# The front of mixture one: slot rows copied out in pairs by ScalarE, second half turned amid the logits

**Trace summary.** The page is one execution under the profiler, slowest core; times in us unless marked ns, Lnnn a source line. Parts: engine busy times, 40 slices in busy tenths (PEclk is TensorE's granted clock), DMA queues, the critical chain, the costliest instruction groups (busy, mean ns, idle before and its releaser), DMA issues.

```text
span 130.4 us, 2227 instructions; the slowest of 8 cores (128.7 to 130.4 us)
## 1 busy us (share of the span) xinstructions
PE 118.3 (91%) x829; PEld 83.6 (64%) x829; DVE 78.9 (61%) x218; ACT 72.3 (55%) x168; POOL 15.8 (12%) x28
## 2 busy tenths in 40 slices
PE   6968999999998799699999999899997989979992
PEld 2316688533986554579733899389983657468992
DVE  0187778299625665389689825664525896648321
ACT  3025496855550415788695770178682548158960
POOL 0068000000001402700000001230005000200000
PEclk9999999999999999999999999999999999999999
DMA  3999999999999800059700000000000000000001
GB/s 86 222 299 326 330 313 335 360 315 367 318 349 330 290 28 0 0 188 302 319 0 0 0 5 0 5 0 5 0 3 0 0 5 0 5 5 0 0 0 40
DMA packets 2748, 16.79 MB, mean 129 GB/s; under 512 B 304, under 2 KB 816, under 8 KB 2096
## 3 DMA queue, kind: packets, MB, share of 16 engines
q1 hardware_dynamic: 2160, 13.60, 32.2%
q0 software_dynamic: 144, 2.62, 5.7%
q10 hardware_dynamic: 432, 0.40, 1.0%
HBM read 16.49 MB, written 0.13 MB: 127 GB/s over the span
## 4 chain that ended last, share of the span: by engine, by line
PE 66%; DVE 13%; ACT 9%; DMA 4%; POOL 3%; issue 3%; POOLq 0%; DVEq 0%; ACTq 0%
PE ps L569 13%; PE ps L447 11%; PE ps L341 9%; PE ps L475 6%; PE ps L413 5%; PE ps L487 5%; DMA gate_up<-in_slot_embeds 4%; PE ps L389 3%; ACT gate_up L693 3%; PE ps L609 3%; PE ps L595 3%; ACT silu_out L823 2%; PE ps L433 1%; DVE slot_stat L933 1%; PE ps L347 1%
## 5 line engine op out<-in xcount | busy, mean ns | idle before, releaser
L347 PE MATMUL ps<-zeros 128*128 128x512 bf16 x66 | 18.5, 414 | 2.0 <-DVE zeros L986 1.2
L447 PE MATMUL ps<-w_gate,slots_t 128*64 128x512 f32 x64 | 14.2, 595 | 0.0
L1026 DVE SCALAR_TENSOR_TENSOR gate_up<-ps,rz_s,w_gate 128x512 f32<-128x512 f32 x16 | 11.6, 746 | 3.8 <-PE ps L447 3.5
L569 PE MATMUL ps<-act_hi,ffw_hi 128*128 128x256 f32 x64 | 12.3, 293 | 0.6 <-ACT act_hi L827 0.6
L347 PEld LDWEIGHTS ps<-zeros 128*128 128x128 bf16 x66 | 6.5, 105 | 9.4 <-issue 2.7
L569 PE MATMUL ps<-act_lo,ffw_hi 128*128 128x256 f32 x64 | 11.0, 279 | 0.0
L341 PE MATMUL ps<-first,gate_up 128*128 128x128 f32 x72 | 10.5, 277 | 0.3 <-ACT gate_up L693 0.2
L1132 DVE TENSOR_TENSOR act_lo<-act_whole,act_hi 128x256 fp32r<-128x256 f32 x16 | 6.8, 423 | 6.3 <-ACT act_whole L842 5.6
L569 PEld LDWEIGHTS ps<-act_hi,ffw_hi 128*128 128x128 f32 x64 | 9.5, 188 | 1.6 <-ACT act_hi L827 1.0
L341 PEld LDWEIGHTS ps<-first,gate_up 128*128 128x128 f32 x72 | 8.2, 141 | 3.3 <-DVE gate_up L1033 1.6
L447 PEld LDWEIGHTS ps<-w_gate,slots_t 128*64 128x64 f32 x64 | 4.4, 137 | 8.3 <-issue 8.0
(11 more groups left out here) (174 smaller groups left out, 211.6 us busy)
## 6 DMA issues: line engine op xcount, KB each, us to landing
w_gate<-in_w_gate SPq DMA_DIRECT2D x8, 768.0 KB, 15.8
ffw<-in_ffw SPq DMA_DIRECT2D x1, 2816.0 KB, 36.7
w_down<-in_w_down SPq DMA_DIRECT2D x2, 1280.0 KB, 26.3
ffw_hi<-in_ffw POOLq DMA_DIRECT2D x1, 2560.0 KB, 11.3
late<-in_late SPq DMA_DIRECT2D x1, 1186.0 KB, 30.9
gate_up<-in_slot_embeds SPq DMA_DIRECT2D x2, 256.0 KB, 6.2
first<-in_first ACTq DMA_DIRECT2D x1, 194.5 KB, 5.5
norm_rows<-in_norm_rows ACTq DMA_DIRECT2D x1, 128.0 KB, 7.4
```

The source lines that it names most:

```text
L347: pe.matmul(ps[:, bank, :], zeros[:, 0:P], zeros[:], start=True, stop=True, skip_group_check=True)
L447: mm = pe.matmul(ps[e * SLOTS:e * SLOTS + SLOTS, GATE_BANK[t % len(GATE_BANK)], :], slots_t[:, t * P + e * SLOTS:t * P + e * SLOTS + SLOTS ...
L569: return pe.matmul(ps[:, 4 * layer + o, 0:SEQ], w[:, at:at + P], view(part[:, layer, k, :]), start=k == 0 and part is act_hi, stop=k == HK ...
L1026: dve.scalar_tensor_tensor(gate_up[:, t, :], ps[:, GATE_BANK[t % len(GATE_BANK)], :], rz_s[:, t:t + 1], w_gate[:, t, 2 * GW:], ALU.mult, A ...
```

**Timings so far.**

| what | value |
|---|---|
| time, median of 3 runs | 132.66 us (132.18 to 132.72) |
| the profiled execution's own time | 132.19 us |
| its span, slowest core | 130.4 us (cores: 128.7 to 130.4) |
| mean granted TensorE clock, every core | 0.999 to 1.000 |
| TensorE matmul busy | 118.3 us, 91% of the span |
| VectorE, ScalarE, GpSimd busy | 78.9, 72.3, 15.8 us |
| `keep_clock` matmuls (L347) | 66, 18.5 us in all |
| landing of `slot_embeds`, `first`, `norm_rows` after issue | 6.2, 5.5, 7.4 us |

**Reference program.**

```python
x = _layernorm(x, norm_g, norm_b)
se = _layernorm(slot_embeds, slot_g, slot_b) * scale          # 16 experts x 64 slots = 1024 rows of 128
logits = jnp.einsum('bnd,esd->bnes', x, se)
dispatch = jax.nn.softmax(logits, axis=1)                     # over tokens
combine = jax.nn.softmax(logits.reshape(b, n, -1), axis=-1)   # over slots
slots = jnp.einsum('bnd,bnes->besd', x, dispatch)
gate = gelu(slots @ Wg + bg); up = slots @ Wu + bu
eout = (gate * up) @ Wd + bd
out = jnp.einsum('bns,bso->bno', combine, eout)
```

**Patch.** The turned rows get four banks, one for each pair of tiles, and ScalarE copies each pair out by an operation of 256 columns; VectorE's copy of the second half is gone. The second half is turned just ahead of the logits' tile 3. VectorE normalises its rows of the second half by subtracting the mean and multiplying, without the shift, which is now formed for the other rows only. GpSimd's affine rows wait until VectorE's rows of the second half are done. The load of `norm_rows` moves from ScalarE's queue to SyncE's, behind the first gate weights. Seven filler matmuls fewer are issued (`turned` 3, `slots` 2, `turned` 3 become one).

```diff
-SLOT_BANK = (2, 3)
+SLOT_BANK = (2, 3, 6, 7)
-WARM = {..., "variance": 4, "turned": 3, "slots": 2, "m0": 3, ...}
+WARM = {..., "variance": 4, "turned": 1, "slots": 1, "m0": 3, ...}
 # SyncE
                 sp.dma_start(w_gate[:, t, :], ins["w_gate"][t]).then_inc(sem(f"ld_gate{t}"), 16)
+                if t == 0:
+                    sp.dma_start(norm_rows[:], ins["norm_rows"]).then_inc(sem("ld_rows"), 16)
 # GpSimd, affine_rows
                     pool.wait_ge(sem("ld_rows"), 16)
+                    pool.wait_ge(sem("slot_normV1"), len(rows_of(1, "V")))
 # TensorE, turn_slot_rows
-                    mm = turn(ps[:, SLOT_BANK[h], half(j)], slot_rows[:, h * SH + j, :])
-                mm.then_inc(sem("slot_turned"), 1)
+                    mm = turn(ps[:, SLOT_BANK[2 * h + j // 2], half(j % 2)], slot_rows[:, h * SH + j, :])
+                    if j % 2:
+                        mm.then_inc(sem("slot_turned"), 1)
 # TensorE, moe_tensor
                     turn_slot_rows(0)
-                    keep_clock(7, WARM["turned"])
+                    keep_clock(0, WARM["turned"])
 ...
                     if st == "m0":
-                        if k == 2:
-                            keep_clock(7, WARM["slots"])
-                            turn_slot_rows(1)
-                            keep_clock(7, WARM["turned"])
-                        pe.wait_ge(sem("slot_t"), k // 2 + 1)
+                        pe.wait_ge(sem("slot_t"), k + 1)
 ...
                         t = 2 * k + h
+                        if st == "m0" and t == 3:
+                            turn_slot_rows(1)
 # ScalarE
-                    act.dma_start(norm_rows[:], ins["norm_rows"]).then_inc(sem("ld_rows"), 16)
 ...
-                def slots_turned_out(h):
-                    act.wait_ge(sem("slot_turned"), h + 1)
-                    act.activation(slot_t[:, h * 512:h * 512 + 512], ps[:, SLOT_BANK[h], :], ACT.Identity,
+                def slots_turned_out(k):
+                    act.wait_ge(sem("slot_turned"), k + 1)
+                    act.activation(slot_t[:, k * 256:k * 256 + 256], ps[:, SLOT_BANK[k], 0:256], ACT.Identity,
 ...
                     slots_turned_out(0)
+                    slots_turned_out(1)
                     slot_norms(1)
+                    slots_turned_out(2)
+                    slots_turned_out(3)
 # VectorE, slot_norms and slot_shift
-                dve.wait_ge(sem("slot_shift"), h + 1)
+                dve.wait_ge(sem("slot_rstd"), h + 1)
-                    dve.tensor_scalar(..., slot_r[:, 1, t:t + 1], slot_stat[:, t, 0:1], ALU.mult, ALU.add)
+                    dve.tensor_scalar(..., slot_stat[:, t, 0:1], slot_r[:, 1, t:t + 1], ALU.subtract, ALU.mult)
-                cut = slice(h * SH, h * SH + SH)
+                cut = slice(h * SH + ROWS_BY[h].count("V"), h * SH + SH)
 # VectorE, moe_vector
-                    logit_maximum(st, 0)
-                    slots_turned_out(1)
-                    for k in range(1, BANKS_L):
+                    for k in range(BANKS_L):
                         logit_maximum(st, k)
```

More of the change, by code:

```diff
@@ L70 @@
 TURN_BANK = {"m0": (4, 5), "m1": (4, 5), "f0": (7, 5), "fa": (6, 7), "f1": (6, 7)}
-WARM = {"start": 14, "landed": 5, "variance": 4, "turned": 3, "slots": 2, "m0": 3, "la_features": 2, "la_kv": 2, "la_sums": 3, "m1": 10, "f0": 4, "fa_sums": 3, "fa": 8}
+WARM = {"start": 14, "landed": 5, "variance": 4, "turned": 1, "slots": 1, "m0": 3, "la_features": 2, "la_kv": 2, "la_sums": 3, "m1": 10, "f0": 4, "fa_sums": 3, "fa": 8}
 STAGES = ("m0", "la", "m1", "f0", "fa", "f1")
@@ L359, in turn_slot_rows @@
                     pe.wait_ge(sem(f"slot_norm{who}{h}"), ROWS_BY[h][:j + 1].count(who))
-                    mm = turn(ps[:, SLOT_BANK[h], half(j)], slot_rows[:, h * SH + j, :])
-                mm.then_inc(sem("slot_turned"), 1)
+                    mm = turn(ps[:, SLOT_BANK[2 * h + j // 2], half(j % 2)], slot_rows[:, h * SH + j, :])
+                    if j % 2:
+                        mm.then_inc(sem("slot_turned"), 1)
             def moe_tensor(st):
                 if st == "m0":
-                    pe.wait_ge(sem("zeros"), 1)
+                    pe.wait_ge(sem("front_const"), 1)
                     keep_clock(0, WARM["start"])
@@ L734, in moe_scalar @@
                     tokens_out(0)
-                    act.wait_ge(sem("slot_col"), 2)
+                    act.wait_ge(sem("front_const"), 3)
                     slots_turned_out(0)
+                    slots_turned_out(1)
                     slot_norms(1)
+                    slots_turned_out(2)
+                    slots_turned_out(3)
                 else:
@@ L941, in slot_moments @@
                 dve.tensor_scalar(slot_r[:, 0, cut], slot_stat[:, cut, 1], LN_EPS, None, ALU.add).then_inc(sem("slot_var"), 1)
[L943 to L947, removed]
             def token_out(st, i):
@@ L959, in slot_norms @@
             def slot_norms(h):
-                dve.wait_ge(sem("slot_shift"), h + 1)
+                dve.wait_ge(sem("slot_rstd"), h + 1)
                 for t in rows_of(h, "V"):
-                    dve.tensor_scalar(slot_rows[:, t, :], slot_rows[:, t, :], slot_r[:, 1, t:t + 1], slot_stat[:, t, 0:1], ALU.mult, ALU.add)\
+                    dve.tensor_scalar(slot_rows[:, t, :], slot_rows[:, t, :], slot_stat[:, t, 0:1], slot_r[:, 1, t:t + 1], ALU.subtract, ALU.mult)\
                         .then_inc(sem(f"slot_normV{h}"), 1)
@@ L974, in slot_columns @@
                 for k, name in enumerate(("slot_g", "slot_b")):
-                    dve.tensor_tensor(slot_col[:, k:k + 1], early_col(name), early_col("scale"), ALU.mult).then_inc(sem("slot_col"), 1)
+                    dve.tensor_tensor(slot_col[:, k:k + 1], early_col(name), early_col("scale"), ALU.mult).then_inc(sem("front_const"), 1)
             def low_half_maximum(u):
@@ L985, in moe_vector @@
                 if st == "m0":
-                    dve.memset(zeros[:], 0.0).then_inc(sem("zeros"), 1)
+                    dve.memset(zeros[:], 0.0).then_inc(sem("front_const"), 1)
                     slot_statistics(0)
```

**Estimate beforehand.** The prediction took the front to be bound by a relay between engines, not any one; 1.4 to 1.8 us there plus perhaps a tenth or two gave about 1.7 us off 132.66, so 131.0 us, range 130.2 to 132.1.

**Effect.** The kernel now needs 0.89% more time.

The changed kernel takes 133.84 us (median of six runs, 133.10 to 135.15) beside 132.34 us for the kernel before on the same chip; the ratio is 1.0089, with a 95% interval of 1.0061 to 1.0118. It is slower by about 0.9%, where 131.0 us was forecast.

What follows compares the result with a forecast made beforehand.

Steps and rivals of the forecast that it cites:

- what follows moves up whole: After the front: its gain carries to the kernel's end, since the gate and down weights land early enough; about 1.7 us.
- The relay in the front is worth 1.4 to 1.8 us: First mixture's front: three banks of exponentials end at 16.8 to 17.1 instead of 18.54, 1.4 to 1.8 us off the path.
- The shift: Second half of the front: 0.17 us instead of 0.68 with affine rows moved away; ScalarE's norms start near 11.85.
- that of the copies: ScalarE's copies of turned rows in the front: 0.47 us per 256-column operation out of PSUM.
- the exponentials of three banks: ScalarE in the front, after the copies: exponentials without a gap, 0.93 to 1.03 us a bank.
- Slower, if TensorE is granted its lower clock through the logits for want of the seven fillers: Front's logits: 3.9 us would double, giving about 135 us; chance 0.06 for slower by over 0.5%.
- An earlier landing of the slot rows could add a tenth or two: Start of the front: slot rows land earlier without the norm rows beside them, adding a tenth or two.

**Why the prediction was wrong.**

The forecast was 131.0 us by a gain of about 1.7 us in the front of the first mixture, the stretch up to its gate matmuls; measured were 133.84 us, 0.9% slower by the ratio. The gain in the front came. The step that failed is the next one, that what follows moves up whole: the down weights took back more than half of the gain on the mean of the cores, and a new gap at a branch, which the forecast put at nothing, took more than the rest.

- **The main cause.** At the start of the first feed-forward stage, some 65 us behind the change, TensorE now stands idle for 1.02 to 1.81 us on every core, where the kernel before has no gap. The change drops seven filler matmuls (matmuls on zeros), and with their weight loads 14 instructions, from TensorE's program; a block of instructions that was fetched 1.4 to 1.7 us ahead of the flag on which the program branches is now fetched 0.8 to 1.35 us behind it. With the changed kernel's filler columns kept and cut into seven more matmuls, and nothing else touched, the gap is gone on all cores and the time is 131.73 us, 0.9985 of the kernel before (0.9948 to 1.0021), against 1.0089; this kernel is called the repaired one here. The kernel before with seven of its first fillers left out gets the gap on seven of eight cores, and the eighth is the one whose fetch still came ahead of the flag. That the fetch is TensorE's own, and that the branch is what it waits for, is inferred from this order and not seen by itself. The Trainium skill ("Runtime: NRT & Kernel Launch", Instruction fetch mechanics) says that instructions are streamed in blocks of 16 KiB ahead of their use, and that a taken branch to a place outside the loaded window has to wait for a fetch of the target's block. The trace agrees in the size of the blocks, with 0.03 MB in two packets of the instruction queue around the branch, and in the wait: wherever the fetch came late, the fillers start 2.5 to 3.1 us behind it.
- **The relay in the front is worth 1.4 to 1.8 us: right.** From a core's first slot statistics to its first gate matmul it is 16.84 us instead of 18.40, a gain of 1.56. The shift takes 0.16 instead of 0.68 us, and ScalarE runs its exponentials without a gap. One price was a little low, that of the copies, 0.51 to 0.57 us instead of 0.47; the exponentials of three banks took 2.74 us, 0.91 a bank, where 0.93 to 1.03 was reckoned.
- **What follows moves up whole, since the gate and down weights land early enough: wrong, and this is the step that failed.** The down weights land near 31 us on every core. The trace of the kernel before says so; of its slowest core, core 7:

```profile
L269 SPq DMA_DIRECT2D w_down<-in_w_down x2: 586/684/782, 6.9 to 7.7; - x2
DMA to landing us min/median/max: 24.9/26.3/27.7
```

The first half is issued at 6.9 and lands 24.9 us later, so at 31.8; this core's first down projection started at 32.60. That leaves 0.8 us, half of the gain that was to be carried on. Two of eight cores waited for the down weights in the kernel before, all eight do after: the mean stretch from gates to down grew from 8.52 to 9.40 us, which takes 0.88 of the 1.56 us. With 1.8 MB of gate biases left out of the load ahead of them, and the gap at the branch repaired, the stretch was 8.35 us on all cores. For the time it counted for less, as the cores that end last waited least: against the repaired kernel this brought the mean span from 128.8 to 127.8 us, but the slowest from 129.6 to 129.0.

- **Slower, if TensorE is granted its lower clock through the logits for want of the seven fillers: not that way.** In the profiled execution the granted clock was 1.00 through the logits on every core. It fell on one core later: core 0 stood idle for 2.30 us for the down weights, and from 32.3 to 35.7 us its clock was 0.50, the level of 1.2 instead of 2.4 GHz. All six runs of the changed kernel have at least one core with a mean of 0.986 or 0.987; none of the 43 runs of the kernel before beside the experiments has, and one of twelve with the norm rows' load alone moved. Of the repaired kernel three of ten runs have one, with five fillers in the idle time none of ten: this points at that idle time and does not show it, and where the clock fell in the changed kernel's other five runs is not on record. In the kernel before with seven first fillers left out it fell once behind the gap at the branch. Seven runs of the repaired kernel without a drop took 131.34 to 131.95 us, three with one 132.60 to 133.14; by the medians, 131.65 and 132.92, a drop costs 1.3 us where it makes its core the last. In the changed kernel it is the smaller part: in the four runs of the ratio the last core at full clock has a span of 131.0 to 131.3 us, the core with the drop one of 131.0 to 131.8.
- **An earlier landing of the slot rows could add a tenth or two: not so.** The norm rows' load moved by itself leaves the time at 132.49 us beside 132.52.

Put together for the cores at full clock: 1.56 us won, 0.88 lost to the down weights, 1.29 to the gap at the branch, which makes them 0.6 us longer; their spans average 130.3 us in the changed kernel's profiled execution and 129.6 before. The slowest core bears the clock's drop beside that. What is left open: in all four kernels with the changed front (the changed and the repaired one, and the repaired one with five more fillers or without the biases) the time is 2.0 to 2.2 us above the slowest span, in the kernel before 1.7 to 1.9. These 0.3 us lie outside the span; neither the norm rows' load nor the shorter TensorE program brings them (1.7 to 1.8 us with each alone), and no trace here shows where they are spent. How many instructions either way put the fetch ahead of the flag is open too: only 14 fewer were tried.

**What to carry to other kernels.**

Before a gain is carried to the end of a kernel, look up when the next stage's weights land (issue time plus time to landing, of the half that is wanted first) beside when they will then be wanted. Where a program branches on a value computed at run time, the number of instructions ahead of the branch can matter by itself, as 14 did here: after any edit, even of fillers, look at the gap behind each branch, and try to move it by cutting fillers into more or fewer matmuls of the same total columns.

Fillers behind such a gap can put it on the path. In the changed kernel the ten fillers start at 81.2 to 82.6 us, and on seven of the eight cores the first rows to be turned were not ready by then (on core 2 they were, 0.23 us before). By these rows most of the gap would cost nothing without those fillers; that is an estimate, no run leaves them out, and the clock might fall for it.

**What the runs showed of the hardware.**

- Dropping 14 of TensorE's instructions brought 1.0 to 2.8 us of idle time at a branch some 65 us further on. Over 64 core traces it came in all 15 in which a 16 KB packet of the instruction queue came behind the flag, and in none of the 49 in which it came ahead. The chain shows nothing of it but "issue"; the instruction queue's packets in the view of the DMA traffic give it away.
- An idle TensorE is followed by a lower clock only on some cores and in some runs. Windows of the changed kernel's core 0 (us, then PE, PEld, DVE, ACT and POOL busy, granted clock, DMA share, GB/s):

```profile
20.00:29.00 9.00, 8.77 (x47) 3.60 (x45) 6.92 (x11) 6.00 (x11) 0.00 (x0) 1.00 1.02 343
29.00:31.07 2.07, 0.00 (x0) 0.03 (x1) 0.62 (x1) 1.07 (x2) 0.00 (x0) 1.00 0.94 302
31.07:32.31 1.24, 1.24 (x23) 1.24 (x25) 0.10 (x1) 0.00 (x0) 0.00 (x0) 1.00 1.00 355
32.32:35.70 3.38, 3.38 (x24) 3.05 (x21) 1.33 (x3) 0.58 (x1) 0.00 (x0) 0.50 0.99 339
35.72:36.60 0.88, 0.88 (x10) 0.76 (x10) 0.00 (x0) 0.44 (x1) 0.00 (x0) 1.00 1.20 376
36.60:40.00 3.40, 3.40 (x45) 3.15 (x46) 1.07 (x4) 1.42 (x2) 0.00 (x0) 1.00 1.08 371
```

The clock is whole through the idle stretch itself and falls to half only once the work is back, 1.2 us after it; cores 2 and 5 stood idle for 1.72 and 1.88 us at the same place in the same execution and kept 1.00. In the kernel before with seven first fillers left out, a core's clock fell behind 2.77 us of idle time, another's behind 1.67 us, while a third kept 1.00 behind 2.52 us.
